# MoE feed-forward behind a causal attention: the first-layer weight split moved into the attention loop and through DRAM, with the routing steps placed earlier and 39 tiles in place of 40

**Profile.** The page is one execution under the profiler, slowest core; times in us unless marked ns, Lnnn a source line. Parts: engine busy times, 40 slices in busy tenths (PEclk is TensorE's granted clock), DMA queues, the critical chain, the costliest instruction groups (busy, mean ns, idle before and its releaser), DMA issues. The chain is left out here.

```text
span 1262.4 us, 28537 instructions
## 1 busy us (share of the span) xinstructions
PE 1125.2 (89%) x8626; PEld 622.9 (49%) x8627; DVE 831.9 (66%) x1405; ACT 711.6 (56%) x1585; POOL 345.4 (27%) x361
## 2 busy tenths in 40 slices
PE   4998999999999999999999999999961349999997
PEld 2655554333443444444443443433311149999996
DVE  5743348777778778878778777778501626676665
ACT  2554453676676676676667667666742324444443
POOL 5643240221322323223223223133231402111111
PEclk9998997999999999999999999999975569999999
DMA  4599955665664754845745756663014456666662
GB/s 138 217 311 273 344 212 145 114 97 118 122 110 99 130 95 104 143 76 113 135 77 125 121 91 123 110 107 86 25 41 161 161 199 223 235 231 224 238 236 99
DMA packets 96228, 189.67 MB, mean 150 GB/s; under 512 B 18029, under 2 KB 58799, under 8 KB 89904
## 3 DMA queue, kind: packets, MB, share of 16 engines
q1 hardware_dynamic: 92720, 180.56, 56.0%
q0 software_dynamic: 3456, 8.46, 2.4%
HBM read 95.95 MB, written 46.88 MB: 113 GB/s over the span
## 5 line engine op out<-in xcount | busy, mean ns | idle before, releaser
L122 DVE TENSOR_REDUCE nm<-psA 128x1 f32<-128x640 f32 x500 | 502.8, 1021 | 147.5 <-PE psA L117 140.5
L1032 ACT ACTIVATE wide<-psS 128x512 f32<-128x512 f32 (+1 forms) x896 | 445.7, 575 | 190.1 <-PE psS L1087 188.1
L1087 PE MATMUL psS<-W 104*128 104x512 bf16 (+3 forms) x1024 | 288.8, 346 | 15.5 <-ACT wide L1032 14.0
L1099 PE MATMUL psO<-wide,W 128*32 128x512 f32 (+3 forms) x2048 | 226.8, 526 | 1.7 <-POOL wide L746 1.6
L115 PE MATMUL psA<-W 96*128 96x512 bf16 x500 | 193.6, 387 | 7.1 <-ACT wide L1032 3.3
L746 POOL TENSOR_SCALAR_AFFINE_SELECT wide<-wide 128x512 f32<-128x512 f32 x128 | 78.3, 635 | 438.8 <-ACT wide L1032 438.8
L1087 PEld LDWEIGHTS psS<-W 104*128 104x128 bf16 x1024 | 79.6, 97 | 229.4 <-ACT wide L1032 188.1
L1422 ACT ACTIVATE g<-fH,b1T 128x128 f32<-128x128 f32 x320 | 91.4, 368 | 118.8 <-PE fH L1511 115.8
L116 PE MATMUL psA<-W 96*128 96x128 bf16 x500 | 150.9, 302 | 0.0
L1511 PE MATMUL fH<-hh,wide 128*128 128x128 bf16 x1920 | 121.8, 221 | 5.6 <-DVE hh L1448 5.6
L1511 PEld LDWEIGHTS fH<-hh,wide 128*128 128x128 bf16 x1920 | 115.1, 99 | 7.8 <-issue 6.1
(11 more groups left out here) (176 smaller groups left out, 1222.0 us busy)
## 6 DMA issues: line engine op xcount, KB each, us to landing
wide<-W SPq DMA_DIRECT2D x40, 1024.0 KB
W<-qk_parts SPq DMA_DIRECT2D x192, 128.0 KB, 5.1
qk_parts<-part SPq DMA_DIRECT2D x16, 1152.0 KB, 6.3
v_quads<-vs SPq DMA_DIRECT2D x8, 2048.0 KB, 9.6
W<-v_quads SPq DMA_DIRECT2D x32, 512.0 KB, 7.1
W<-qk_parts SPq DMA_DIRECT2D x192, 64.0 KB, 4.6
stage<-in_L_ffn_w_dram SPq DMA_DIRECT2D x16, 512.0 KB, 4.0
wide<-in_L_ffn_w_dram SPq DMA_DIRECT2D x4, 2048.0 KB, 7.9
```

The costliest lines, as they stand in the source:

```text
L122: return dve.tensor_reduce(c[f"nm{q % 2}"][:, i, h:h + 1], ps[:, 0:TM + (i + 1) * P], AX.X, ALU.max, negate=True)
L1032: act.activation(pr[g % 2][:, h, 512 * k:512 * k + width(bank)], psS[cols_r.bank(kind, "exp", q, u, k)][:, 0:width(bank)], ACT.Exp).then_i ...
L1087: ins = pe.matmul(ps[:, at:at + nq], ks[q][0:SROWS + MROWS, h, kb * P:(kb + 1) * P], qs[q][0:SROWS + MROWS, h, q0:T], start=True, stop=True)
L1099: ins = pe.matmul(psO[32 * h:32 * h + 32, q0:T], vq[q][:, kb, h, :], pr[g % 2][:, h, at:at + T - q0], start=kb == 0, stop=kb == KB - 1)
```

**Old kernel.**

| what | us |
|---|---|
| median of 3 runs | 1264.35 (1259.81 to 1264.52) |
| the profiled execution's own time | 1264.11 |
| its span | 1262.4 |
| PE busy | 1125.2 (89%) |
| DVE busy | 831.9 (66%) |
| ACT busy | 711.6 (56%) |
| POOL busy | 345.4 (27%) |
| granted TensorE clock, mean | 0.951 |
| last copy of attention's output on ACT (`raw`) | 937.79, for 0.60 |
| last copy of `slots` on DVE, last batch | 1002.42, for 0.34 |

**Task.**

```python
# x, ctx_1024: (8, 512, 256) f32; HEADS = 16; E, D, F, GATE_DIM = 8, 256, 1024, 16
def _L0_xattn_ref(x, mem, Wq, Wkv, Wout, bout):
    q = x @ Wq
    kv = jnp.concatenate((mem, x), axis=1) @ Wkv
    k, v = jnp.split(kv, 2, axis=-1)                      # then split in 16 heads of 16
    dots = jnp.einsum('bhid,bhjd->bhij', q, k) * scale
    dots = jnp.where(j_idx > i_idx + mem_len, -jnp.inf, dots)
    attn = jax.nn.softmax(dots, axis=-1)
    out = jnp.einsum('bhij,bhjd->bhid', attn, v)          # heads joined again
    return out @ Wout + bout

def _L0_ffn_ref(hidden_states, w_red, wg, w1, b1, w2, b2):
    red = x @ w_red                                       # x: (4096, 256)
    wg_n = wg / jnp.maximum(jnp.linalg.norm(wg, axis=1, keepdims=True), 0.0001)
    gates = jax.nn.softmax(red @ wg_n.T, axis=1)
    idx = jnp.argmax(gates, axis=1)                       # one expert of 8 for each token
    scores = jnp.take_along_axis(gates, idx[:, None], axis=1)
    h = jax.nn.gelu(jnp.einsum('td,edf->etf', x, w1) + b1[:, None, :], approximate=False)
    y = jnp.einsum('etf,efd->etd', h, w2) + b2[:, None, :]
    out = jnp.take_along_axis(y, idx[None, :, None], axis=0)[0]
    return out * scores

x = x + jnp.tanh(g_xattn[0]) * _L0_xattn_ref(_layernorm(x), ctx_1024, ...)
x = x + jnp.tanh(g_ffn[0]) * _L0_ffn_ref(_layernorm(x), ...)
```

**Change tried.** The first-layer weights are loaded in halves within the attention loop, split by GpSimd in steps 1 and 2, and stored as high and low pairs to a DRAM array `w1_split`; the third block loads each tile's pair from there. The second-layer halves of a batch are split in step 0 of the next batch. The logits, ranks and scatter of the routing stand in earlier units, the scatter ahead of the diagonal selects of step 3. Behind the loop, the splits of the last second-layer halves remain on GpSimd, and the pad rows wait for the last scatter. There are 39 tiles. The diff, cut to its core:

```diff
@@ -41,7 +41,7 @@
 CAP = TOK + P
 DUMMY = E * CAP
 ROW = D + 4
-TILES = 40
+TILES = 39
 NOTOK = 1 << 20
 MASKED = -1e30
 
...
@@ -454,30 +454,7 @@
                 batches(pe, body)
 
 
-def w1_views(c, w):
-
-    n = 2 * KC * 2 * FF
-    v = c["W1"][:, w * n:(w + 1) * n].rearrange("p (k a n) -> p k a n", a=2, n=FF)
-    return v[:, :, 0, :], v[:, :, 1, :], c[f"wide{w % 2}"][:].rearrange("p (k n) -> p k n", n=FF)
-
-
-def load_w1(sp, c, w1, w, w1_in):
-    sp.dma_start(w1_views(c, w)[2], w1[2 * w:2 * w + 2].rearrange("e (k p) n -> p (e k) n", p=P)).then_inc(w1_in[w % 2], 16)
-
-
-def high_w1(act, c, w, w1_in, w1_hi):
-    hi, lo, t = w1_views(c, w)
-    act.wait_ge(w1_in[w % 2], 16 * (w // 2) + 16)
-    act.activation(hi, t, ACT.Copy).then_inc(w1_hi, 1)
-
-
-def low_w1(eng, c, w, w1_hi):
-    hi, lo, t = w1_views(c, w)
-    eng.wait_ge(w1_hi, w + 1)
-    return eng.tensor_tensor(lo, t, hi, ALU.subtract)
-
-
-def attend(nc, c, ar, x, w1, b1, w2, parts_d, v_d, sums_d, inv_d, rows_d):
+def attend(nc, c, ar, x, w1, b1, w2, parts_d, v_d, w1s_d, sums_d, inv_d, rows_d):
...
@@ -494,7 +471,9 @@
 
         qs, ks, vq, stk_in, v_in = ar.qs, ar.ks, ar.vq, ar.stk_in, ar.v_in
         pr = [c[f"wide{p}"][:].rearrange("p (h n) -> p h n", h=HQ) for p in range(2)]
-        stage = [sb(f"stage{p}", [P, FC * D // 2], F32) for p in range(2)]
+        stage = [sb(f"stage{p}", [P, FF], F32) for p in range(2)]
+        w1p = [c["W2"][:, ((E - 1) * KC + k) * 2 * FF:((E - 1) * KC + k + 1) * 2 * FF].rearrange("p (s n) -> p s n", s=2)
+               for k in range(KC)]
         nm = [c[f"nm{p}"] for p in range(2)]
         mp = sb("mp", [P, NB, 2, HQ], BF16)
         mT = [sb(f"mT{p}", [MROWS, T], BF16) for p in range(2)]
...
@@ -586,8 +565,8 @@
             return d, (2 + u // 4) % HQ, u % 4
 
         SHIFT_AT = 11
-        TAIL_ROW = {(1, 10): 0, (1, 12): 1, (1, 14): 2, (2, 0): 3, (3, 4): 7, (3, 12): 8}
-        TAIL_COL = {(2, 12): 4, (2, 14): 5, (3, 1): 6}
+        TAIL_ROW = {(1, 10): 0, (1, 12): 1, (1, 14): 2, (2, 0): 3, (2, 14): 7, (3, 2): 8}
+        TAIL_COL = {(2, 8): 4, (2, 10): 5, (2, 12): 6}
         STEPS = [(q, u) for q in range(QUADS) for u in range(16)]
 
         def row_names(first, last):
...
@@ -657,6 +636,23 @@
                         for h in range(P // DH):
                             o = P // DH * k + h
                             sp.dma_start(hT[DH * h:DH * (h + 1), k, :], inv_d[o:o + 1, :].to_broadcast([DH, T])).then_inc(r_in, 16)
+
+                def load_weights(b, q):
+
+                    wait(sp, w_lo, 4 * b + q - 1)
+                    sp.sem_inc(passed_sp, 1)
+                    if q < 2:
+                        src = w1[bass.ds(b, 1), q * P:(q + 1) * P, :].rearrange("a p n -> p (a n)")
+                        sp.dma_start(stage[q][:], src).then_inc(stage_in[q], 16)
+                    else:
+                        src = w2[bass.ds(b, 1), (q - 2) * FF // 2:(q - 1) * FF // 2, :].rearrange("a (k p) n -> p (a k) n", p=P)
+                        sp.dma_start(stage[q - 2][:].rearrange("p (k n) -> p k n", n=D), src).then_inc(stage_in[q - 2], 16)
+
+                def store_w1(b, k):
+
+                    sp.wait_ge(w_lo, 4 * b + k + 1)
+                    sp.sem_inc(passed_sp, 1)
+                    sp.dma_start(w1s_d[bass.ds(b, 1), :, k].rearrange("a p s n -> p (a s) n"), w1p[k]).then_inc(w1_st[k], 16)
 
                 sp.dma_start(b1n, b1.rearrange("e (c p) -> (e c) p", p=P)).then_inc(bias_in, 16)
                 ar.wait_stores(sp)
...
@@ -684,11 +680,9 @@
                             if not first:
                                 sp.wait_ge(col_done, cols_r.count(b, kind, "tail", 5))
                             load_x(b)
-                        if q < 2:
-                            wait(sp, w2_lo, 2 * b + q - 1)
-                            sp.dma_start(stage[q][:].rearrange("p (k n) -> p k n", n=D),
-                                         w2[bass.ds(b, 1), q * FF // 2:(q + 1) * FF // 2, :]
-                                         .rearrange("a (k p) n -> p (a k) n", p=P)).then_inc(w2_in[q], 16)
+                        load_weights(b, q)
+                        if q in (1, 2):
+                            store_w1(b, q - 1)
                         if not (last and q == QUADS - 1):
                             send_shift((q + 1) % QUADS, cols_r.count(b, kind, "shift", q))
                         if q == 0 and not first:
...
@@ -697,15 +691,12 @@
                 iterate(sp, body)
 
                 sp.wait_ge(pv_done, 4 * B * QUADS)
-                sp.wait_ge(row_out, 16 * NB * (B - 1))
                 repack(B * QUADS - 1, QUADS - 1)
                 collect(B - 1)
                 spread(B - 1)
-                for w in range(4):
-                    if w >= 2:
-                        sp.wait_ge(w1_lo[w - 2], 1)
-                    load_w1(sp, c, w1, w, w1_in)
-
+                for k in range(KC):
+                    sp.wait_ge(w1_st[k], 16 * E)
+                sp.wait_ge(row_out, 16 * NB * B)
                 sp.wait_ge(pad_ready, 1)
                 for e in range(E):
                     behind = sp.value_load(padi[0:1, e:e + 1], min_val=0, max_val=DUMMY - P)
...
@@ -746,35 +737,50 @@
                         pool.affine_select(out=diagonal, in_=diagonal, compare_op=ALU.is_ge, fill=0.0, base=0,
                                            pattern=[[0, HQ], [1, P]], channel_multiplier=-1).then_inc(cleared, 1)
 
+                def split(hi, lo, t, loaded, k, n):
+
+                    pool.wait_ge(stage_in[k], loaded)
+                    pool.sem_inc(passed_pool, 1)
+                    pool.tensor_copy(hi, t).then_inc(w_hi, 1)
+                    pool.wait_ge(w_hi, n)
+                    pool.sem_inc(passed_pool, 1)
+                    pool.tensor_tensor(lo, t, hi, ALU.subtract).then_inc(w_lo, 1)
+
+                def split_w1(b, k):
+
+                    wait(pool, w1_st[k], 16 * b)
+                    split(w1p[k][:, 0, :], w1p[k][:, 1, :], stage[k][:], 32 * b + 16, k, 4 * b + k + 1)
+
                 def split_w2(b, k):
 
+                    if isinstance(b, int) and b == E - 1:
+                        pool.wait_ge(w1_st[k], 16 * E)
                     v = c["W2"][:, bass.ds(b * (FC * 2 * D) + k * FC * D, FC * D)].rearrange("p (k a n) -> p k a n", a=2, n=D)
-                    t = stage[k][:].rearrange("p (k n) -> p k n", n=D)
-                    pool.wait_ge(w2_in[k], 16 * (b + 1))
-                    pool.sem_inc(passed_pool, 1)
-                    pool.tensor_copy(v[:, :, 0, :], t).then_inc(w2_hi, 1)
-                    pool.wait_ge(w2_hi, 2 * b + k + 1)
-                    pool.sem_inc(passed_pool, 1)
-                    pool.tensor_tensor(v[:, :, 1, :], t, v[:, :, 0, :], ALU.subtract).then_inc(w2_lo, 1)
+                    split(v[:, :, 0, :], v[:, :, 1, :], stage[k][:].rearrange("p (k n) -> p k n", n=D), 32 * b + 32, k, 4 * b + k + 3)
 
                 def body(b, first, last):
                     kind = (first, last)
                     for q in range(QUADS):
-                        if q in (1, 3):
-                            split_w2(b, q // 2)
+                        if q == 0 and not first:
+                            split_w2(b - 1, 0)
+                            split_w2(b - 1, 1)
+                        elif q in (1, 2):
+                            split_w1(b, q - 1)
                         if q == 2 and not first:
                             rstd(b - 1)
+                        if q == 3 and not first:
+                            scatter(b - 1)
                         clear(b, kind, q, 2)
                         clear(b, kind, q, 3)
                         if q == 0 and not first:
                             divide(b - 1)
                         if q == 3 and not first:
-                            scatter(b - 1)
                             pool.wait_ge(row_out, 16 * NB * b)
 
                 iterate(pool, body)
+                split_w2(B - 1, 0)
+                split_w2(B - 1, 1)
                 divide(B - 1)
-                low_w1(pool, c, 1, w1_hi).then_inc(w1_lo[1], 1)
                 rstd(B - 1)
                 scatter(B - 1)
                 pool.wait_ge(row_out, 16 * NB * B)
...
@@ -829,6 +835,7 @@
                         k.add(dve.tensor_scalar(c["tokf"][:], c["tokf"][:], float(T), None, ALU.add))
 
                     def stats(n):
+                        dve.wait_ge(row_read, rows_r.count(b, kind, name, n))
                         ins = dve.bn_stats(st[:, n, :], row[:, n, 0:D])
                         if n == NB - 1:
                             k.add(ins)
@@ -905,13 +912,13 @@
                         ins.then_inc(idx_ready, 1)
                         assert k.n == N_T, k.n
 
-                    return [lambda: x1(0), lambda: x1(1), lambda: x1(2), lambda: x1(3), token, lambda: stats(0), lambda: stats(1), lambda: stats(2),
```

(64 more changed lines are left out.)

**Estimate beforehand.** PE sets the pace until attention ends, then a chain of short steps, then PE again. Slots 18.5 us earlier minus 7 for the pads nets 11.5; 1264.35 - 11.5 - 5.8 + 1 = 1248.0 us, range 1240 to 1260.

**Effect.** The kernel now needs 1.7% less time.

The changed kernel takes 1241.43 us (1239.8 to 1242.33) where the kernel before takes 1264.42 (1259.81 to 1264.52): a ratio of 0.9825, with a 95% interval of 0.9801 to 0.985. It is faster, by 23 us where 16.4 were forecast; the forecast range was 1240 to 1260.

The account below looks back on a forecast made before the run.

Parts of the forecast that it names:

- the main gain: Chain behind attention: without the first-layer split the second projection pair follows at once and the token cast is short; 13.9 us saved.
- the earlier scatter: End of attention: with the last-but-one scatter placed earlier, the repack starts within 0.5 us of the copy, saving 4.7 us.
- the copy that was named as the strongest danger: Third block: the 1 MB pair load from DRAM might take 8.6 us, adding 18 us; 1273 us with selects' loss.
- 1 was allowed: Attention loop: GpSimd's 3.2 us splits and 2 MB more per batch hide beside PE, costing 1 us in all.
- The wait before the repack: Behind attention's last copy: the repack, held 5.2 us by the last-but-one scatter, would start 4.7 us sooner.
- The 18.5 forecast: Chain from attention's end to the routing slots: slots ready some 18.5 us earlier.
- minus 7: Between slots and third block: pads wait for the scatter, first row load 22 us behind slots instead of 15; 7 us lost.
- One tile less: Third block: one tile of 74 matmuls fewer saves 5.8 us of PE time, once.

**Why the prediction was right, and where its terms were off.**

The prediction was faster, 1248 us in a range of 1240 to 1260, and 1241.43 us were measured. The mechanism of the main gain was right. Two terms were mis-sized, the earlier scatter was not what the repack needed, and the copy that was named as the strongest danger brought a gain.

**The main cause: the low parts of the first-layer split no longer stand in the last batch's routing chain.** A low part is the subtraction that gives the lower half of a split weight. The prediction said that VectorE's low part kept the two pairs of output projections 8.9 us apart, and that the token cast was slow beside GpSimd's low part, 13.9 us for both. With nothing else put back into the changed kernel, the first two low parts with their loads and high parts made the chain's second norm start 13.65 us later (983.81 for 970.16) and the span 13.2 us longer, 1254.62 us in place of 1241.43. VectorE's alone held it by 9.8 us although the operation takes 4.42, because the engine waited in program order for a load and a high part while a finished projection lay in PSUM; GpSimd's gave the other 3.9 through a cast of four numbers a partition that took 4.31 us instead of 0.17. From the repack to the slots 15.0 us fell, 1.1 more than forecast. Of these, 1.2 did not come back with the two low parts. About 1 us of it lies behind the projections, where one statistic of the norm follows the cast instead of four (0.42 us for 1.40; from the projections' end to the normal it was 8.75 us before and 7.74 with the two low parts back); the prediction did not count that, and it was not tried alone.

The same work within the attention loop lengthened that loop little: from the first exponential to the last it went from 212.3 to 934.9 before, and from 210.9 to 936.3 after, 722.6 and 725.4 us. That is 2.8 us where 1 was allowed. It is 724.8 to 726.5 in all five further runs with the change, and 722.0 in the one other run without it; which of the moved pieces costs it was not tried. The end of attention came only 1.4 us later, because the first exponential came 1.4 us earlier; that is not the change's doing as far as the runs show, since it came at 210.5 in the other run without the change.

**The wait before the repack.** SyncE waited for a scatter that the repack does not need. Forecast 4.7 us, 5.1 in the traces; the kernel before without that one wait took 1255.72 us against 1260.77. That the scatter had to come earlier for it was wrong: GpSimd, the engine that scatters, had 10.44 idle us left in that run before its product was due. The wait and the stretch behind it gave 5.1 + 15.0 = 20.1 us, and attention ended 1.4 later, so that the slots came 18.67 us earlier. The 18.5 forecast were for the chain alone: that the two numbers meet is partly luck.

**The pads behind the scatter: mis-sized.** The step read "minus 7": the first row load would come 22 us behind the slots instead of 15. It came 20.1 behind. With SyncE's wait for the last scatter left out of the changed kernel it comes after 12.1, and the kernel takes 1234.16 us for 1241.43, so that the new wait costs 8.0 us in this stretch and 6.9 in the span. The difference between before and after is only 5.2, because the 15 us of before held a loss of their own, of 2.9: the scatter's last issue took 4.57 us instead of 0.96, beside VectorE's last low part of 4.41 us. The pads were not its cause, as beside them alone it took 0.96; that the low part was the cause rests on two traces with it and six without, not on a run that takes out this low part only. The prediction carried the time from the last pad's issue to the row load over unchanged, 6.35 us; it was 3.26.

**The third block: mis-sized, and with its risk on the wrong side.** One tile less was forecast at 5.8 us, and the block fell by 9.5. A tile costs 5.46 us, from 40 tiles in the changed kernel. The 5.8 came from a window that held the block's slow start, 156 products in its first 20 us; 664 products in 50 us of steady running before give 50 * 74 / 664 = 5.57. The rest came mainly from the source of the pair's 1 MB copy, which the prediction did not count as a gain. With the copy from SBUF, PE does 664 products in 50 us before and 663 in the changed kernel, which then takes 1246.28 us; with the copy from DRAM 675. In the traces 0.08 us more for each of 38 intervals between results, (215.3 / 39 - 206.9 / 38), make 2.9 us, and about 1 us more went between the first row load and the first result (22.1 before, 21.1 after). The prediction named the copy from DRAM as its strongest danger, on the strength of a bias load of the same size that took 8.6 us; it lands in 4.9. That load was a broadcast of one row to all partitions beside other transfers, and no measure for a copy that reads 8 KB of its own for each partition; which of the two made it slow was not tried.

In sum: +1.4 to the end of attention, -5.1 and -15.0 for the chain to the slots, +5.2 for the pads, -9.5 for the third block, 23.0 us in the span. The forecast had +1, -4.7, -13.9, +7 and -5.8, 16.4 us. Four of the five terms made the gain too small, by 7.0 us together, and one made it too large by 0.4. The measured time lies only 1.4 us inside the lower end of the forecast range, so that the range held with some luck.

**What to carry to other kernels.**

Work that runs beside a dependent chain is free only if it doesn't stand in program order ahead of a link of it: an operation of 4.4 us cost 9.8, since the engine also waited for the operation's inputs. When the work is moved, look at each wait that is added or dropped in the same edit: here the added one cost 8.0 us in its stretch and the dropped one gave 5.1, against 13.7 for the moved work itself. And before a slow operation is copied into a sum, ask what ran beside it.

**What the runs showed of the hardware that was not expected.**

**VectorE and GpSimd held each other up until the other's operation ended, and only in some pairs.** A cast of 128x4 numbers on VectorE took 4.31 us, from 976.58 until GpSimd's operation (972.92, for 7.93) ended at 980.85; with that operation gone, it took 0.17. In the kernel before the same cast took 4.36 us. In the other direction, GpSimd's issue of an indirect DMA took 4.57 us and ended 0.84 us behind a VectorE operation with two SBUF inputs, and 4.56 in a second trace with the same pair; without it, 0.96. VectorE's reads of PSUM and its statistics ran at their usual 0.42 and 0.43 us beside the same GpSimd operation. The Trainium skill, page "SBUF — State Buffer", section "SBUF: two separate sides", says that the two engines share one port pair under an exclusive lock that is held for a whole instruction, and that a VectorE operation takes it in a 2-port mode or, against a GpSimd operation that reads SBUF, with two SBUF inputs. Both directions of the trace agree with it, also in that the loser waits for the end instead of running slower. In the second the issue does read its offsets (`slots`) from SBUF; that this read is what waited was not isolated.

**With copies from SBUF to SBUF, engines that take no part in them got less done.** With pairs of 1 MB from SBUF, VectorE stood 13.2 us in 28 idle stretches that no wait explains, ahead of the operation that needs a tile's expert number from SBUF; with pairs from DRAM 0.6 us in 3. PE did 663 products in 50 us instead of 675, at full granted clock in both. The same page says, in the same section, that a DMA cannot be slowed by a compute operation nor the other way round. The runs don't show an operation that is itself slowed: the lengths of single products are the same (219 ns on average in the first layer, both ways), and the loss lies between them. That the engines' reads of numbers from SBUF into registers are what is held up fits where the idle time lies, but was not isolated and stays open.
